# First row gathers of an expert layer: offsets read from the token table itself, the next expert's weights loaded behind them, and the Gelu table loaded beforehand

**Profiler page.** One profiled execution on the slowest core, in us unless ns is written; L12 is line 12 of the kernel. 1 busy time (PEld: TensorE's weight loads), 2 busy tenths in 40 slices (PEclk: granted clock), 3 DMA queues, 4 the chain that ended last, 5 costly groups with the idle time before them and its releaser, 6 DMA issues. The chain is left out here.

```text
span 573.9 us, 11233 instructions
## 1 busy us (share of the span) xinstructions
PE 508.0 (89%) x3437; PEld 474.1 (83%) x3437; DVE 343.3 (60%) x983; ACT 234.9 (41%) x524; POOL 254.7 (44%) x303
## 2 busy tenths in 40 slices
PE   4986775481999999999999999999999999999980
PEld 2765663241999999999999999999999999999980
DVE  6588889883566566554665564566466566553520
ACT  1145556220545345534444453454445345533320
POOL 8146566105114454535354455435535454543332
PEclk9998786555999999999999999999999999999996
DMA  6425553106114523442343244245224522232121
GB/s 176 143 82 180 184 185 130 57 1 212 33 20 112 130 47 104 88 96 46 109 121 60 36 125 119 48 110 128 46 46 110 127 48 47 41 55 27 19 29 22
DMA packets 40135, 50.20 MB, mean 87 GB/s; under 512 B 4512, under 2 KB 35848, under 8 KB 40096
## 3 DMA queue, kind: packets, MB, share of 16 engines
q0 software_dynamic: 13280, 18.05, 18.2%
q1 hardware_dynamic: 22592, 27.38, 14.9%
q10 hardware_dynamic: 4224, 4.33, 2.3%
HBM read 32.14 MB, written 17.60 MB: 87 GB/s over the span
## 5 line engine op out<-in xcount | busy, mean ns | idle before, releaser
L503 POOL DMA_INDIRECT out_dram<-y_out,unit_token x72 | 116.6, 1620 | 205.6 <-ACT y_out L618 102.3
L604 ACT ACTIVATE h_f<-bank,b1T 128x384 f32<-128x384 f32 (+1 forms) x192 | 106.8, 559 | 190.3 <-PE bank L1193 182.1
L953 DVE CAST h_hi<-h_f 128x384 fp32r<-128x384 f32 (+1 forms) x192 | 72.1, 376 | 172.0 <-ACT h_f L604 170.4
L1210 PE MATMUL bank<-w_hi,h_hi 128*128 128x256 f32 (+1 forms) x576 | 163.4, 284 | 0.0
L1211 PE MATMUL bank<-w_lo,h_hi 128*128 128x256 f32 (+1 forms) x576 | 161.1, 280 | 0.0
L1212 PE MATMUL bank<-w_hi,h_lo 128*128 128x256 f32 (+1 forms) x576 | 160.7, 279 | 0.0
L1189 PE MATMUL bank<-in_hi,w_hi 128*128 128x384 f32 (+1 forms) x384 | 127.2, 331 | 0.7 <-ACT in_hi L595 0.7
L1193 PE MATMUL bank<-in_lo,w_hi 128*128 128x384 f32 (+1 forms) x384 | 126.2, 329 | 0.0
L1190 PE MATMUL bank<-in_hi,w_lo 128*128 128x384 f32 (+1 forms) x384 | 126.1, 328 | 0.0
L1211 PEld LDWEIGHTS bank<-w_lo,h_hi 128*128 128x128 f32 (+1 forms) x576 | 104.2, 181 | 0.8
L1210 PEld LDWEIGHTS bank<-w_hi,h_hi 128*128 128x128 f32 (+1 forms) x576 | 104.2, 181 | 0.5
(11 more groups left out here) (168 smaller groups left out, 518.8 us busy)
## 6 DMA issues: line engine op xcount, KB each, us to landing
w_raw<-in_L_ffn_W_dram SPq DMA_DIRECT2D x16, 1024.0 KB, 5.2
rows_scratch<-rows ACTq DMA_DIRECT2D x8, 528.0 KB, 3.0
x_sb<-in_x_dram SPq DMA_DIRECT2D x16, 256.0 KB, 2.9
out_dram<-x SPq DMA_DIRECT2D x16, 256.0 KB, 3.0
gathered<-rows_scratch,unit_token POOLq DMA_INDIRECT x72, 2.9
out_dram<-y_out,unit_token POOLq DMA_INDIRECT x72, 3.8
b_wide<-in_L_ffn_b_dram SPq DMA_DIRECT2D x8, 128.0 KB, 3.2
wq_sb<-in_L_xattn_Wq_dram SPq DMA_DIRECT2D x1, 256.0 KB, 3.2
```

Source lines behind the costliest of these rows:

```text
L503: pool.indirect_dma_start(out[:, :], bass.IndirectOffsetOnAxis(ap=unit_token[0:n_rows, u, j:j + 1], axis=0), y_out[0:n_rows, j, :], None, ...
L604: act.activation(h_f32[:, chunk % 3, 0:N], ps_up[chunk % 3][:, 0:N], ACT.Gelu, bias=cols(b1T, HC * e + c, 1)).then_inc(gelu_made, 1)
L953: dve.tensor_copy(h_hi[u % 2][:, c, 0:N], h_f32[:, chunk % 3, 0:N]).then_inc(h_hi_made, 1)
L1210: pe.matmul(to, hi, w2_hi[par][:, c, :], start=(c == 0), stop=False)
```

**Starting point.**

| what | value |
|---|---|
| time, median of 3 runs | 575.86 us (575.46 to 579.55) |
| the profiled execution | 576.03 us, its span 573.9 us |
| PE (TensorE) busy | 508.0 us, 89% of the span |
| DVE (VectorE), POOL (GpSimd), ACT (ScalarE) busy | 343.3, 254.7, 234.9 us |
| last matmul of part 2 ends | 129.06 us |
| W1, W2 of the second expert issued | 128.36 and 133.52 us |
| first use of that W1 on ScalarE | 157.83 us |
| mean granted clock of TensorE | 0.931 of full speed |

**Computes.**

```python
x = x + _L0_xattn_ref(_layernorm(x, axis=-1), ctx_768, ...)
x = x + _L0_ffn_ref(_layernorm(x, axis=-1), ...)

def _L0_ffn_ref(x, Wg, W1, b1, W2, b2):
    gates = jax.nn.softmax(xf @ Wg.T, axis=-1)
    topw, topi = jax.lax.top_k(gates, K)
    ...
    buf = jnp.zeros((E, C + 1, D), xf.dtype).at[e_ord, pos].add(x_disp)[:, :C]
    h = jax.nn.gelu(jnp.einsum('ecd,edh->ech', buf, W1) + b1[:, None, :], approximate=False)
    y = jnp.einsum('ech,ehd->ecd', h, W2) + b2[:, None, :]
    ...
    out = jnp.einsum('tk,tkd->td', cw, y_tk)
```

**Patch.** The nine gathers of the first three units are issued first, one after another, with their offsets read from `slot_token` directly; the copies of the offsets follow them. The three gathers of unit 0 signal a semaphore each, and TensorE transposes each tile behind its own. The sync engine waits for the gathers of unit 1 before it loads the second expert's weights. ScalarE runs one small Gelu, into a column that nobody reads, ahead of the first unit.

```diff
--- before.py
+++ after.py
@@ -96,6 +96,7 @@
         w2_hi = [sb(f"w2_hi{i}", [P, HC, D], F32R) for i in range(2)]
         w2_lo = [sb(f"w2_lo{i}", [P, HC, D], F32R) for i in range(2)]
         b2_wide = sb("b2_wide", [P, 2, D])
+        trash_gelu = sb("trash_gelu", [P, 1])
         gathered = sb("gathered", [P, 3, UT, ROW])
 
 
@@ -249,6 +250,8 @@
         b2_in = [sem("b2_in0"), sem("b2_in1")]
         w1_hi_made, w1_lo_made, w2_hi_made, w2_lo_made = sem("w1_hi_made"), sem("w1_lo_made"), sem("w2_hi_made"), sem("w2_lo_made")
         rows_in = [sem(f"rows_in{i}") for i in range(3)]
+        first_in = [sem(f"first_in{i}") for i in range(UT)]
+        gelu_loaded = sem("gelu_loaded")
         unit_token_made, gate_copied = sem("unit_token_made"), sem("gate_copied")
         turned, in_hi_made, in_lo_made = sem("turned"), sem("in_hi_made"), sem("in_lo_made")
         up_made, gelu_made, h_hi_made, h_lo_made = sem("up_made"), sem("gelu_made"), sem("h_hi_made"), sem("h_lo_made")
@@ -387,6 +390,7 @@
                     sp.wait_ge(y_summed, UT * UE * e + UT)
                     load_b2(e + 1, (u // UE + 1) % 2)
 
+            sp.wait_ge(rows_in[1], 16 * UT)
             steps_of_part3(sp, step3)
             sp.wait_ge(y_added, 16 * (UT * UNITS + UT))
 
@@ -480,9 +484,14 @@
                 pool.wait_ge(x1_stored[ring], 16 * (PAIRS // 2 + 1))
             pool.wait_ge(slots_ready, 1)
             for u in range(3):
+                for j in range(UT):
+                    n_rows = tile_rows(u, j)
+                    pool.indirect_dma_start(
+                        gathered[0:n_rows, u, j, :], None, rows_dram[:, :],
+                        bass.IndirectOffsetOnAxis(ap=slot_token[0:n_rows, UT * u + j:UT * u + j + 1], axis=0),
+                    ).then_inc(rows_in[u] if u else first_in[j], 16)
+            for u in range(3):
                 unit_tokens(0, u)
-                for j in range(UT):
-                    gather(0, u, j)
 
             def step3(it, u, last):
                 unit = BODY * it + u
@@ -587,6 +596,9 @@
                 token_rows(chunk)
 
 
+            act.wait_ge(small_copied, 3)
+            act.activation(trash_gelu[:], b1T[:, 0:1], ACT.Gelu).then_inc(gelu_loaded, 1)
+
             def input_high(it, u):
                 unit, N = BODY * it + u, unit_cols(u)
                 for k in range(KD):
@@ -603,7 +615,6 @@
                 act.sem_inc(act_waits, 1)
                 act.activation(h_f32[:, chunk % 3, 0:N], ps_up[chunk % 3][:, 0:N], ACT.Gelu, bias=cols(b1T, HC * e + c, 1)).then_inc(gelu_made, 1)
 
-            act.wait_ge(small_copied, 3)
             input_high(0, 0)
             for c in range(HC):
                 if c == HC // 2:
@@ -1166,7 +1177,7 @@
             def turn(it, u):
 
                 unit, ring = BODY * it + u, u % 3
-                pe.wait_ge(rows_in[ring], 16 * UT * (2 * it + u // 3 + 1))
+                pe.wait_ge(rows_in[ring], 16 * UT * (2 * it + u // 3 + (ring > 0)))
                 pe.wait_ge(in_lo_made, KD * unit)
                 for k in range(KD):
                     for j in range(UT):
@@ -1213,7 +1224,11 @@
                     if c == HC - 1:
                         ins.then_inc(down_made, 1)
 
-            turn(0, 0)
+            for j in range(UT):
+                pe.wait_ge(first_in[j], 16)
+                for k in range(KD):
+                    ins = pe.transpose(ps_turn[k][:, j * P:(j + 1) * P], gathered[:, 0, j, k * P:(k + 1) * P], ident[:])
+            ins.then_inc(turned, 1)
             for c in range(HC):
                 if c == HC // 2:
                     turn(0, 1)
```

**Outcome.** Change in run time: -0.61%.

The changed kernel took 574.22 us, the median of 20 runs, against 578.2 us for 20 runs of the kernel before. The two medians differ by 4.0 us (0.7%); the ratio worked out from all the runs is 0.9939, 95% interval 0.9918 to 0.9961, so 0.6% faster. The time lies 0.6 us above the range of the forecast. The profiled execution took 576.3 us with a span of 574.2 us, which is not less than the 573.9 us of before; the reason is in the next rows.

What follows compares the result with a forecast made beforehand. TensorE, where the change acts, was taken as bound by data, idle until unit 0's third gather lands. Gains of 1.3, 2.5 and 1.0 us (4.8), less 0.3 for the clock, gave 4.5 us net: 571.3 us, range 569.6 to 573.6.

Steps and rivals of the forecast that it cites:

- whatever the start of part 3 gains reaches the end nearly whole: From part 3's start to the kernel's end: TensorE is busy nearly throughout, so little of the start's gain is lost.
- The third gather is issued 1.3 us sooner: Start of part 3: without the offsets copy and its handover, the third gather starts at 134.1 instead of 135.36 us.
- The gather lands 2.5 us sooner without the second expert's loads beside it: Third gather of unit 0: without those loads it lands at about 137.1 us, a further 2.5 us gained.
- Transposing each tile as it lands gives 1.0 us: TensorE's transposes of unit 0: two of three tiles go before the third gather lands, leaving 0.5 of 1.54 us behind it.
- The clock, rising a little later against the new start, costs 0.3 us: TensorE's start in part 3: tiles arriving singly make work sparser, so the clock may rise late, losing 0.3 us.
- The table load is worth nothing: ScalarE's 1.28 us table load at 145.56 us: TensorE was busy without a gap then, so moving it gains nothing.
- The strongest way to a slower kernel: Delayed weights collide with unit 2's gathers and ScalarE waits, or the clock rises late: 6 us more, about 577.5 us.
- not 8 as forecast: Second expert's weights: they land some 8 us later than before, still ahead of their use.

**Why the forecast had the start right and the time wrong.**

The forecast was 4.5 us of gain, 571.3 us. The numbers of the table are us behind the start of the last step on the token table, which removes the scatter of the parts before the experts; "five experts" is the time from the issue of W1 for the third expert to that for the eighth. Each row is one traced execution.

| kernel | first matmul of layer 1 | clock rises | five experts | last matmul |
|---|---|---|---|---|
| before | 12.45 | 15.4 | 257.69 | 426.4 |
| changed | 8.18 | 11.9 | 258.80 | 424.3 |
| before, with only a 32-byte shift | 11.87 | 15.4 | 258.79 | 427.9 |
| changed, shifted by 64 bytes | 8.22 | 12.3 | 258.43 | 423.9 |
| before, weights behind the gathers | 9.65 | 14.5 | 257.69 | 424.4 |
| changed, weights not behind | 11.31 | 14.4 | 258.80 | 427.2 |
| changed, no shift | 8.18 | 11.1 | 257.69 | 422.1 |
| changed, no shift, no early Gelu | 8.21 | 12.3 | 257.67 | 422.6 |

**The main cause of the gain** is that the second expert's weights no longer travel with the first gathers. They delayed the third gather of unit 0 from 2.8 to 5.6 us. The one wait that holds them back, put alone into the kernel before, brought the first layer forward by 2.8 us and the time from 576.5 to 574.1 us (ratio 0.9957). The changed kernel without that wait was not faster than the kernel before (578.3 against 576.5 us).

**The main cause of the miss** is a term that the forecast did not have. Its sum holds 1.3, 2.5 and 1.0 us gained at the start and 0.3 us lost to the clock, and it said that whatever the start of part 3 gains reaches the end nearly whole, since TensorE is busy from there on. But that holds only if the busy stretch stays as long, and it grew by 1.8 us: five experts took 1.11 us more, which for all eight makes an estimate of 1.8 us, and the way from the first matmul of layer 1 to the last matmul took 2.2 us more, of which 0.4 are the clock's. The column of 4 bytes for the small Gelu moves all buffers behind it by 32 bytes, and with them the pace of the matmuls. The kernel before with nothing but that column took 258.79 us for five experts, as the changed kernel with its 258.80. The changed kernel without the column shows the 257.69 us of before, and its last matmul comes 2.2 us sooner than with the column (0.4 of them by an earlier clock). It took 573.2 us with the small Gelu and 572.2 us without it, both inside the range of the forecast (569.6 to 573.6). The diff showed the allocation, and the forecast passed over it.

Point by point:

- *The third gather is issued 1.3 us sooner.* It was 0.6 us (4.63 us before, 4.03 after). The forecast dropped both the copy of the offsets and the 0.95 us behind it. Only the copy went: the first gather still starts 0.93 us behind the end of the step that makes its offsets (134.13 against 132.97 + 0.23). That lead stands ahead of the indirect DMA with the copy (0.95 us) and without it (0.93).
- *The gather lands 2.5 us sooner without the second expert's loads beside it.* It was 2.8 us (5.57 to 2.81 us from issue to the first transpose behind it).
- *Transposing each tile as it lands gives 1.0 us.* It was 0.9 us: from the landing of the third tile to the first layer it took 2.25 us before and 1.34 after. Together the start gained 4.3 us, against 4.8 in the sum.
- *The clock, rising a little later against the new start, costs 0.3 us.* It was 0.4 us: TensorE worked at 1.2 GHz for 3.0 us of the first layer before and for 3.7 us after, and half of the difference is lost. From the first matmul of the layer to full clock it took 2.9 to 4.8 us in these traces, so a single execution may lose up to 0.9 us or lose nothing. With the wait alone a start 2.8 us sooner raised the clock only 0.9 us sooner.
- *The table load is worth nothing.* Right: without the early Gelu the load of 1.28 us stood ahead of the first Gelu, and TensorE did not wait. The Trainium skill, ScalarE: Activation LUTs, section What ACT_TABLE_LOAD costs, gives about 1283 ns for the load, and the rows of this case agree with their 1.28 us. Its drain of about 1380 ns on top does not show here. In the changed kernel the load began at 127.81 us, 0.01 us behind the end of the instruction before it, and the small Gelu began at 129.10 us, again 0.01 us behind the end of the load.
- *The strongest way to a slower kernel: late weights collide with the gathers of unit 2, 577.5 us.* The collision came, its price did not. The three gathers of unit 2 were issued at 142.00, 143.25 and 144.50 us, around the weights' issues at 143.85 and 144.42, and landed after 2.8, 3.9 and 6.4 us. The first weights landed at 151.25 us and were first read at 156.13. TensorE waited for nothing from 145 us to its last matmul. The weights landed some 16 and 12 us later, counted from the table step, and not 8 as forecast, and even so the slack was enough.

The sum for the last matmul: 4.3 us gained at the start, 0.4 lost to the clock, 1.8 to the addresses, leaves the 2.1 us of the traces. Without the shift the same sum gives 3.9 us, near the 4.5 that was forecast, and the trace shows 4.3, with the clock rising early.

The times seem to say more than the traces' 2.1 us: the medians differ by 4.0 us, and the ratio gives 3.5 us (0.6% of 578.2), with an interval of 2.3 to 4.7. The single times tell why. The times of each kernel fall into two groups. Of the kernel before, 9 of 20 runs took 575.0 to 576.5 us and 11 took 578.1 us or more; of the changed kernel, 14 of 20 took 573.1 to 574.8 us and 6 took 575.8 us or more. In the traces the groups go with the time of the parts before the experts: in the three executions from a lower group the last step on the token table began at 130.6 to 131.0 us, in the five from an upper group at 132.9 to 136.2 us. The medians of the lower groups, 575.9 and 573.9 us, differ by 2.0 us, which agrees with the traces. The rest of the 4.0 us is that fewer of the changed kernel's runs fell into the upper group. That this is the change's doing is not shown, since for the kernel before alone the share varied from set to set: 11 of 20 runs took over 577.5 us here, 11 of 35 and 3 of 11 in two other sets. Whether the shift, which moves the buffers of parts 1 and 2 as well, has a hand in it, these runs do not tell.

The forecast started from 575.86 us, a time of the lower group. Compared within that group the gain was 2.0 us, not 4.5, and that the medians' 4.0 us lies so near to the forecast gain is luck.

The Trainium skill, SBUF — State Buffer, section Operand start alignment, asks that an operand start at a multiple of its element size, and calls this a matter of legality, not speed. All addresses here keep to that rule, with moves of 32 and 64 bytes for elements of 4, and the time moves nevertheless. Which of the moved buffers matters was not tried, and why an address changes the pace stays open.

**What to carry to other kernels.**

When a wait on a small transfer stands on the path, look at what else uses the DMA engines in that stretch: here one wait that let a load with slack go second brought 2.8 of the 4.3 us at the start. When a change moves a start forward ahead of a long busy stretch, compare the length of that stretch too, by an event that recurs in it. A new tensor, even one of 4 bytes, moves all that is allocated behind it, so put it last or reuse one, and compare traces with the same addresses before blaming or praising the code.

**What the runs showed of the hardware that was not expected.**

The pace of a stretch in which TensorE is never idle, at full clock and with fp32r operands (the type of the high and low halves), depended on the SBUF addresses of the buffers that the stretch uses: with the gathered rows and all behind them 32 bytes further the five experts took 258.79 to 258.80 us in three kernels, 64 bytes further 258.43 us in one, and at the old addresses 257.67 to 257.69 us in four. These lengths repeat within 0.02 us while whole times scatter by several us. The two kinds of 256-column matmuls shown above went from 279 and 280 to 282 ns on average, and one kind of the 384-column ones from 341 to 335 ns, with the 32 bytes. The weights, which had not moved, are an operand of each of these matmuls. Which of the moved buffers counts is open.
